# An attention stage between two expert layers: routing moved half a period, K features ahead of Q's, and the Q and K projections read by ScalarE instead of VectorE

## The chip, the cores and the metric

The kernel runs on one core of a Trainium2 chip. The metric is the device time of one execution in microseconds (us); less is better. A core has five engines, each with its own in-order stream of instructions: TensorE (PE in the profile, its weight loads PEld), VectorE (DVE), ScalarE (ACT), GpSimd (POOL) and SyncE (SP, here only DMA issues). They meet through semaphores.

## The reference

Three layers on 8 batches of 512 tokens with 256 features, each on a normalised copy and added back to the stream:

```python
x = x + 0.5 * ffn(layernorm(x), wg, w1, b1, w2, b2)
x = x + attn(layernorm(x), Wq, bq, Wk, bk, Wv, bv, Wo, bo, R)
x = x + 0.5 * ffn(layernorm(x), wg, w1, b1, w2, b2)
```

`attn` is linear attention with 16 heads of 16: q, k and v are projections with bias, a feature map makes `q' = exp(q R - 0.5 |q|^2)` and `k'` likewise (both after a division by 4), and the output is `q' (k'^T v) / (sum(q') + 1e-8)`, projected by Wo with bias bo. `ffn` routes each token to the best of 8 experts (`tokens @ wg`, argmax), gives it a slot in that expert's list by a running count over all tokens (capacity 640), and applies a two-layer ReLU network to the slots.

## The kernel before

Every engine's program is written by hand; the order of the code is the order of execution, and all waits are explicit semaphore counts. Nothing is scheduled by a tool. The first expert layer ends near 321 us of the span, the attention stage runs from there to the last scatter of routed rows near 571 us, and the second expert layer follows.

The attention stage is a software pipeline over the 8 batches. Each engine calls `attend(n, h, r)` for r = 0 to 9 (periods 3 to 6 stand in a hardware loop of two periods each). In period r three batches are in flight: the batch r itself (`early`, r below 8) is normalised, transposed, projected to Q, K and V, and mapped to features; the batch r - 1 (`late`) gets its K'V product, its attention output, the output projection and the sum x2 (`rows`), whose statistics and normalisation for the second layer's routing follow; the batch r - 2 (`placed`) is routed: logits, choice of expert (`route_choose`), count of earlier tokens (`counts`), slot (`route_place`, which ends in `r_idx`), and four indirect DMAs by GpSimd that scatter its rows (`route_scatter`). A period is counted here from the first matmul of the K'V product of its late batch, called kv below, to the next.

Names that the text uses, by the line numbers of the profile. On PE: kv (L759 with `rows_first`), logits (L759 with `wg_hi`, `wg_lo`, 32 products of 8 columns), the attention output, called out (L916), counts (L805 to L809), the Q and K projections (24 matmuls, L759 `wT_hi` on `a_xT_hi`), the transposes of the attention output (L945), V and the output projection y, the features (L968 and L970), `rows_T` (L778, transposes of the routed rows), the kt transposes of K's features (L982) and the token transposes (L895). On VectorE: `norm_stats` (L1225, L1230), the mask that copies the K'V product out of PSUM, `kv` (L1251), the low half of the transposed tokens (L1257), the divided output `o_tok` in `arena` (L1268 to L1276), the Q and K projections read out with their bias (L1289), the shift of the normalisation (L1237), x2 (L1317), the routing's statistics (L1013, L1023) and shift (L1036). On ScalarE: the high half of the transposed tokens (L694), the squares (L708), the normalised tokens (L684), the exponentials of Q (L716) and K (L724), the normalised routed rows (L608), the evacuation of their transposes (L619) and the kt copy of K's features (L731). On GpSimd: the scatter (L526) and the two powers that give 1/sqrt of the variance (L570 for the attention's norm, L510 for the routing's).

PE's `keep_warm` products (L766) compute nothing that is used; the list `WARM_TAIL` sets 7, 8 and 18 of them in period 8.

## Time and profile before

| what | value |
|---|---|
| median of 3 runs | 815.78 us (815.73 to 815.97) |
| the profiled execution's own time | 819.71 us |
| span of the profiled execution | 818.0 us, clock 0.954 |
| PE busy over the span | 727.4 us (89%) |
| VectorE, ScalarE, GpSimd busy | 514.0, 368.7, 272.9 us |

The profiled execution is 3.9 us longer than the median of the unprofiled runs; its span, from the first to the last instruction, is 1.7 us shorter than its own time. All durations below are of that one execution. Times in the trace are counted from the span's start.

### The profile page before, as it was taken

Reading aid. Unit: us, or ns where it says so; the run is one execution under the profiler, and the core shown is the slowest. Engines: PE = TensorE matmul, PEld = TensorE weight load, DVE = VectorE, ACT = ScalarE, POOL = GpSimd, SP = SyncE. Lnnn points to the kernel's source line nnn. Section 1 sums busy time; section 2 is a strip of 40 time slices with the busy share of each in tenths; the row PEclk is TensorE's granted clock in tenths of the full one; section 3 lists DMA queues with packets and bytes.
Section 4 is the critical chain, followed back from the end, with each engine's and each line's share of the span. In section 5 each row is a group of like instructions: output and inputs, shape, how many; then the busy total and the mean of one; then the engine's idle time right before and its main releaser. Section 6 shows DMA issues by size and latency. Waiting matters only on the chain.

```text
span 818.0 us, 15457 instructions
## 1 busy us (share of the span) xinstructions
PE 727.4 (89%) x5695; PEld 544.5 (67%) x5695; DVE 514.0 (63%) x1174; ACT 368.7 (45%) x591; POOL 272.9 (33%) x245
## 2 busy tenths in 40 slices
PE   2457799999999999999999999987999999999993
PEld 2443588787777876466767676763687787777873
DVE  4890467767766763556668666743667767766751
ACT  3740446634743650433543354332545733744550
POOL 3377223451353343001232123224142352343232
PEclk9558799999999999999999999998999999999997
DMA  9972994342432003601220110101332331433000
GB/s 307 334 256 102 312 342 161 103 158 73 142 108 91 31 14 101 209 1 59 72 79 15 52 51 32 43 24 42 115 114 89 127 131 51 142 109 116 8 1 0
DMA packets 63657, 88.21 MB, mean 108 GB/s; under 512 B 5485, under 2 KB 56049, under 8 KB 63416
## 3 DMA queue, kind: packets, MB, share of 16 engines
q1 hardware_dynamic: 56696, 74.05, 27.6%
q0 software_dynamic: 6912, 13.51, 4.8%
q8 instruction: 31, 0.51, 0.3%
q14 instruction: 18, 0.15, 0.1%
HBM read 59.20 MB, written 38.04 MB: 119 GB/s over the span
## 4 chain that ended last, share of the span: by engine, by line
PE 57%; DVE 18%; issue 9%; POOL 7%; ACT 5%; DMA 3%; SPq 0%; POOLq 0%; DVEq 0%; ACTq 0%
PE ps L851 18%; PE ps L865 17%; PE ps L870 9%; PE ps L759 6%; POOL routed L526 4%; DVE w_lo L1164 3%; DVE xs L1149 2%; DVE r_st L1013 2%; DVE arena L1178 1%; PE ps L970 1%; PE ps L968 1%; ACT rows_first L731 1%; DVE arena L1276 1%; ACT r_xn_both L608 1%; ACT r_xn_both L664 1%
## 5 line engine op out<-in xcount | busy, mean ns | idle before, releaser
L664 ACT ACTIVATE arena<-ps,b_cols 128x640 f16<-128x640 f32 x128 | 101.8, 796 | 198.2 <-PE ps L851 114.9
L1178 DVE TENSOR_TENSOR arena<-r_xn_both,arena 128x640 f16<-128x640 f32 x128 | 123.4, 978 | 68.3 <-ACT r_xn_both L664 68.3
L851 PE MATMUL ps<-xT_hi,w_hi 128*128 128x320 f16 x512 | 111.3, 299 | 0.3 <-DVE xT_lo L1172 0.3
L851 PE MATMUL ps<-xT_hi,w_lo 128*128 128x320 f16 x512 | 111.3, 299 | 0.0
L851 PE MATMUL ps<-xT_lo,w_hi 128*128 128x320 f16 x512 | 111.3, 299 | 0.0
L664 ACT ACTIVATE r_xn_both<-ps,b_cols 128x640 f32<-128x640 f32 x128 | 101.2, 791 | 0.0
L865 PE MATMUL ps<-w_hi,arena 128*128 128x256 f16 x640 | 83.0, 273 | 15.6 <-DVE w_lo L1164 12.9
L551 POOL DMA_INDIRECT out_dram<-y_rows,y_idx x40 | 41.3, 1032 | 152.6 <-DVE y_rows L1193 129.5
L551 POOL DMA_INDIRECT x_rows<-y_rows,y_idx x40 | 41.1, 1028 | 153.1 <-DVE y_rows L1193 130.3
L541 POOL TENSOR_SCALAR w_hi<-w_sb 128x1024 f16<-128x1024 f32 x32 | 88.7, 2800 | 0.3
L1187 DVE SCALAR_TENSOR_TENSOR y_b<-ps,b_sb 128x256 f32<-128x256 f32 x80 | 33.9, 424 | 78.7 <-PE ps L870 78.7
L870 PE MATMUL ps<-w_hi,arena 128*128 128x256 f16 x640 | 82.9, 273 | 0.0
L865 PE MATMUL ps<-w_lo,arena 128*128 128x256 f16 x640 | 82.9, 273 | 0.0
L865 PEld LDWEIGHTS ps<-w_hi,arena 128*128 128x128 f16 x640 | 61.4, 98 | 26.3 <-issue 14.9
L526 POOL DMA_INDIRECT routed<-rows,r_idx x32 | 36.8, 1150 | 122.2 <-DVE r_idx L1104 84.8
L865 PEld LDWEIGHTS ps<-w_lo,arena 128*128 128x128 f16 x640 | 62.6, 98 | 7.2
L870 PEld LDWEIGHTS ps<-w_hi,arena 128*128 128x128 f16 x640 | 62.6, 98 | 7.2
L851 PEld LDWEIGHTS ps<-xT_hi,w_hi 128*128 128x128 f16 x512 | 50.0, 98 | 19.6 <-issue 1.0
L851 PEld LDWEIGHTS ps<-xT_hi,w_lo 128*128 128x128 f16 x512 | 50.1, 98 | 19.5
L851 PEld LDWEIGHTS ps<-xT_lo,w_hi 128*128 128x128 f16 x512 | 50.1, 98 | 19.5
L766 PE MATMUL ps<-wT_hi 128*128 128x512 f16 x190 | 49.5, 424 | 5.4 <-POOLq L523 4.2
L1149 DVE TENSOR_SCALAR xs<-xe 128x256 f32<-128x256 f32 x80 | 29.1, 429 | 30.0 <-DMA xe<-routed 30.0
(157 smaller groups left out, 1253.9 us busy)
## 6 DMA issues: line engine op xcount, KB each, us to landing
w_sb<-in_L_ffn_w_dram SPq DMA_DIRECT2D x32, 1024.0 KB, 6.1
routed<-filler SPq DMA_DIRECT2D x2, 5200.0 KB, 28.9
xe<-routed SPq DMA_DIRECT2D x14, 650.0 KB, 4.2
rows_first<-in_L_attn_x_dram SPq DMA_DIRECT2D x8, 512.0 KB, 8.0
out_dram<-rows SPq DMA_DIRECT2D x8, 512.0 KB, 3.1
x<-x_rows SPq DMA_DIRECT2D x7, 512.0 KB, 4.5
b_sb<-in_L_ffn_b_dram SPq DMA_DIRECT2D x1, 1024.0 KB, 14.1
xe<-routed SPq DMA_DIRECT2D x2, 390.0 KB, 3.6
```

The costliest lines, as they stand in the source:

```text
L526: pool.indirect_dma_start(routed[ph], bass.IndirectOffsetOnAxis(ap=route_idx(r)[:, j:j + 1], axis=0), route_rows(r)[:, j, :], None, bounds ...
L541: nc.gpsimd.tensor_scalar(w2_hi[:, i * FM // 2:(i + 1) * FM // 2, :], w2_sb[r % 2][:, i * FM // 2:(i + 1) * FM // 2, :], W_SCALE, None, AL ...
L551: pool.indirect_dma_start(after_ffn[ph], bass.IndirectOffsetOnAxis(ap=y_idx[r % 2][:, s:s + 1], axis=0), y_rows[r % 2][:, s, :], None, bou ...
L664: nc.scalar.activation(dst.rearrange("p (a t) -> p a t", a=2), ps[:, b:b + 2, 0:HALF], ACT.Relu, scale=H_SCALE / W_SCALE, bias=b1_cols[:, ...
L759: mm = nc.tensor.matmul(dst, stationary, moving, start=(i == 0), stop=(i == len(pairs) - 1))
L766: nc.tensor.matmul(ps[:, bank, :], wT_hi[:, 0, 0, 0:P], wT_hi[:, 0, :, :].rearrange("p k d -> p (k d)"), start=True, stop=True)
L851: mm = nc.tensor.matmul(ps[:, b + a, 0:HALF], w_part[:, k, m * P:(m + 1) * P], x_part[:, k, a * HALF:(a + 1) * HALF], start=(k == 0 and i ...
L865: nc.tensor.matmul(ps[:, b, 0:D], hT_hi[:, m, s * P:(s + 1) * P], w_part[:, m, :], start=(m == 0 and w_part is w2_hi), stop=False)
L870: mm = nc.tensor.matmul(ps[:, b, 0:D], hT_lo[:, m, s * P:(s + 1) * P], w2_hi[:, m, :], start=False, stop=(m == FM - 1))
L1149: nc.vector.tensor_scalar(xs[:, s, :], at[:, s, 0:D], at[:, s, RSTD:RSTD + 1], at[:, s, SHIFT:SHIFT + 1], ALU.mult, ALU.add).then_inc(s_xs, 1)
L1178: nc.vector.tensor_tensor(hT_lo[:, m, :], h_full[:, m % 2, :], hT_hi[:, m, :], ALU.subtract).then_inc(s_hlo, 1)
L1187: nc.vector.scalar_tensor_tensor(out=y_b[:, q, :], in0=ps[:, 4 + q, 0:D], scalar=1.0 / (H_SCALE * W_SCALE), in1=b2_sb[:, bass.ds(n - (r // ...
```

## The change

In the attention stage the line numbers of the changed kernel are some 19 to 34 higher than those above. The first list gives the places in PSUM of the second routing's logits and counts: now the columns of banks 2 and 3 that the attention output leaves free. `QK_ORDER` names the four blocks of the projections: 0 and 1 are Q, 2 and 3 are K.

```diff
-        LOGITS, COUNTS = [3, 6], [2, 7]
+        LOGITS, COUNTS = [(3, 0), (2, 3 * (P + NH))], [(2, 0), (3, 3 * (P + NH))]
...
-            return 0 if r < NBAT and r % 2 == 0 else 4
+            return 4 if r < NBAT and r % 2 else 0
+
+        def route_psum(where, r):
+            bank, at = where[r // NBAT]
+            return ps[:, bank, at:at + NJ * E]
...
-        QK_ORDER = [1, 2, 0, 3]
+        QK_ORDER = [2, 3, 1, 0]
...
             def attend(n, h, r):
                 hb = h - 1 if r % 2 == 0 else h
+                if r < NBAT - 1:
+                    norm_rstd(n + 1, h, r + 1)
                 if r >= 2:
                     route_scatter(NBAT + n - 2, NBAT // 2 + h - 1, NBAT + r - 2)
-                if r < NBAT - 1:
-                    norm_rstd(n + 1, h, r + 1)
                 if 1 <= r <= NBAT:
                     route_rstd(NBAT + n - 1, NBAT // 2 + hb, NBAT + r - 1)
...
+            def tokens_T_high(n, h, r):
+                act.wait_ge(s_atp, n + 1)
+                if r >= 1:
+                    act.wait_ge(s_vps, n)
+                for k in range(KD):
+                    nc.scalar.copy(a_xT_hi[:, k, :], ps[:, k, :]).then_inc(s_axhi, 1)
+
+            def square(n, r, i):
+                c = QK_ORDER[i]
+                act.wait_ge(s_qkps, 2 * KD * n + i + 1)
+                if i == 0 and r >= 1:
+                    act.wait_ge(s_fps, 2 * KD * n)
+                nc.scalar.activation(qk[:, c, :], ps[:, 4 + c, :], ACT.Identity, scale=QSCALE / W_SCALE,
+                                     bias=qk_bias[:, c:c + 1]).then_inc(s_qk, 1)
+                nc.scalar.activation(qk2[:, c, :], ps[:, 4 + c, :], ACT.Square, scale=QSCALE / W_SCALE,
+                                     bias=qk_bias[:, c:c + 1]).then_inc(s_qk2, 1)
...
             def attend(n, h, r):
                 early, late, placed = r < NBAT, 1 <= r <= NBAT, r >= 2
+                hn = h if r % 2 == 0 else h + 1
+                if r == 0:
+                    tokens_T_high(0, 0, 0)
+                if placed:
+                    route_evacuate(NBAT + n - 2, h, NBAT + r - 2)
                 if early:
-                    act.wait_ge(s_atp, n + 1)
-                    if r >= 1:
-                        act.wait_ge(s_vps, n)
-                    for k in range(KD):
-                        nc.scalar.copy(a_xT_hi[:, k, :], ps[:, k, :]).then_inc(s_axhi, 1)
+                    square(n, r, 0)
+                    square(n, r, 1)
                 if placed:
                     route_exp(NBAT + n - 2, h, NBAT + r - 2)
                 if late:
...
                 if early:
-                    for i, c in enumerate(QK_ORDER):
-                        act.wait_ge(s_qk, 2 * KD * n + i + 1)
-                        if i == 0 and r >= 1:
-                            act.wait_ge(s_fps, 2 * KD * n)
-                        nc.scalar.activation(qk2[:, c, :], qk[:, c, :], ACT.Square).then_inc(s_qk2, 1)
+                    square(n, r, 2)
+                    square(n, r, 3)
                 if r < NBAT - 1:
                     norm(n + 1, h, r + 1)
                 if early:
-                    for c in range(KD):
-                        act.wait_ge(s_fps, 2 * KD * n + c + 1)
-                        if c == 0 and r >= 2:
-                            act.wait_ge(s_ops, n - 1)
-                        nc.scalar.activation(qf[r % 2][:, c, :], ps[:, 4 + c, :], ACT.Exp).then_inc(s_f, 1)
+                    for i, c in enumerate(QK_ORDER[:KD]):
+                        act.wait_ge(s_fps, 2 * KD * n + i + 1)
+                        if i == 0 and r >= 1:
+                            act.wait_ge(s_ktps, n)
+                        nc.scalar.activation(kf[:, c - KD, :], ps[:, 4 + c, :], ACT.Exp).then_inc(s_f, 1)
                 if late:
                     route_norm(NBAT + n - 1, h, NBAT + r - 1)
                 if early:
-                    for c in range(KD):
-                        act.wait_ge(s_fps, 2 * KD * n + KD + c + 1)
-                        if c == 0 and r >= 1:
-                            act.wait_ge(s_ktps, n)
-                        nc.scalar.activation(kf[:, c, :], ps[:, 4 + KD + c, :], ACT.Exp).then_inc(s_f, 1)
-                if late:
-                    route_evacuate(NBAT + n - 1, h, NBAT + r - 1)
-                if early:
+                    for i, c in enumerate(QK_ORDER[KD:]):
+                        act.wait_ge(s_fps, 2 * KD * n + KD + i + 1)
+                        if i == 0 and r >= 2:
+                            act.wait_ge(s_ops, n - 1)
+                        nc.scalar.activation(qf[r % 2][:, c, :], ps[:, 4 + c, :], ACT.Exp).then_inc(s_f, 1)
...
+                if r < NBAT - 1:
+                    tokens_T_high(n + 1, hn, r + 1)
...
-                if r > NBAT:
-                    pe.wait_ge(s_rxlo, KD * n)
-                elif 2 <= r < NBAT:
+                if 2 <= r < NBAT:
...
+            def tokens_T(n, h, r):
+                if r >= 2:
+                    pe.wait_ge(s_x2, 2 * (n - 1))
...
             def attend(n, h, r):
                 early, late, placed = r < NBAT, 1 <= r <= NBAT, r >= 2
+                hn = h if r % 2 == 0 else h + 1
                 b, rb = n - 1, r - 1
                 if r == 0:
+                    tokens_T(0, 0, 0)
                     keep_warm(7, WARM_X1[1])
...
                 if placed:
-                    logits(NBAT + n - 2, h, NBAT + r - 2)
+                    if early:
+                        pe.wait_ge(s_axlo, KD * (n + 1))
+                    else:
+                        pe.wait_ge(s_x2, 2 * (n - 1))
+                    rows_T(NBAT + n - 2, h, NBAT + r - 2)
                 if late:
                     pe.wait_ge(s_kv, b + 1)
+                    pe.wait_ge(s_f, 2 * KD * (b + 1))
...
                     mm.then_inc(s_ops, 1)
+                if early:
+                    pe.wait_ge(s_axlo, KD * (n + 1))
+                    project(n, r, 0)
+                    project(n, r, 1)
+                if late:
+                    pe.wait_ge(s_o, b + 1)
+                if placed:
+                    logits(NBAT + n - 2, h, NBAT + r - 2)
+                if early:
+                    project(n, r, 2)
+                    project(n, r, 3)
+                if r == NBAT:
+                    keep_warm(5, WARM_TAIL[0])
                 if placed:
                     counts(NBAT + n - 2, h, NBAT + r - 2)
-                if early:
-                    pe.wait_ge(s_axlo, KD * (n + 1))
...
-                if r == NBAT:
-                    keep_warm(5, WARM_TAIL[0])
                 if late:
-                    pe.wait_ge(s_o, b + 1)
...
                     mm.then_inc(s_otp, 1)
                 if early:
+                    if placed:
+                        pe.wait_ge(s_rdl, NBAT + n - 1)
+                        pe.wait_ge(s_req, NBAT + n - 1)
+                        pe.wait_ge(s_rpm, NBAT + n - 1)
...
                 if early:
-                    for c in range(2 * KD):
-                        if c == 0:
-                            pe.wait_ge(s_qk, 2 * KD * (n + 1))
+                    pe.wait_ge(s_qk2, 2 * KD * (n + 1))
+                    for c in QK_ORDER:
...
-                if late:
-                    if early:
-                        pe.wait_ge(s_f, 2 * KD * n + KD)
-                    rows_T(NBAT + b, h, NBAT + rb)
                 if early:
-                    pe.wait_ge(s_f, 2 * KD * (n + 1))
+                    pe.wait_ge(s_f, 2 * KD * n + KD)
...
                     mm.then_inc(s_ktps, 1)
+                if r < NBAT - 1:
+                    tokens_T(n + 1, hn, r + 1)
...
+                if early:
+                    tokens_T_low(n, h, r)
                 if r < NBAT - 1:
                     norm_stats(n + 1, hn, r + 1)
                 if late:
...
-                if early:
-                    for k in range(KD):
...
                 if placed:
-                    route_choose(NBAT + n - 2, h, NBAT + r - 2)
-                    route_seen(NBAT + n - 2, h, NBAT + r - 2)
+                    route_low(NBAT + n - 2, h, NBAT + r - 2)
                 if late:
...
                 if placed:
+                    route_choose(NBAT + n - 2, h, NBAT + r - 2)
+                    route_seen(NBAT + n - 2, h, NBAT + r - 2)
+                if r < NBAT - 1:
+                    norm_shift(n + 1, hn, r + 1)
+                if placed:
                     route_place(NBAT + n - 2, h, NBAT + r - 2)
-                if early:
-                    for i, c in enumerate(QK_ORDER):
-                        dve.wait_ge(s_qkps, 2 * KD * n + i + 1)
...
-                if r < NBAT - 1:
-                    norm_shift(n + 1, hn, r + 1)
                 if late:
...
                     route_shift(NBAT + b, NBAT // 2 + hb, NBAT + rb)
-                    route_low(NBAT + b, NBAT // 2 + hb, NBAT + rb)
```

The order of instructions moves at two places that matter below. The first is VectorE at the end of period 1 and the start of period 2. Before, it goes from the routing's shift to `route_low`, then the statistics of the next batch (BN_STATS and BN_AGGR of `a_st`, `a_mv`), the mask `kv`, and the low half of the tokens:

```order
L1036 SCALAR_TENSOR_TENSOR rows<-r_mv,rows 128x4 [waits s_rrs]
L1030 TENSOR_TENSOR r_xT_lo<-ps,r_xT_hi 128x512 [waits s_rxhi] x2
L1225 BN_STATS a_st<-x_1 128x6 [waits s_ax_odd]
L1225 BN_STATS a_st<-x_1 128x6 x3
L1230 BN_AGGR a_mv<-a_st 128x2 [waits s_ast]
L1230 BN_AGGR a_mv<-a_st 128x2 x3
L1251 TENSOR_TENSOR kv<-ps,same_head 128x2x128 [waits s_ops,s_kvps]
L1257 TENSOR_TENSOR a_xT_lo<-ps,a_xT_hi 128x512 [waits s_axhi] x2
```

And in the changed kernel, from the same shift on:

```order
L1062 SCALAR_TENSOR_TENSOR rows<-r_mv,rows 128x4 [waits s_rrs]
L1269 TENSOR_TENSOR a_xT_lo<-ps,a_xT_hi 128x512 [waits s_axhi] x2
L1251 BN_STATS a_st<-x_1 128x6 [waits s_ax_odd]
L1251 BN_STATS a_st<-x_1 128x6 x3
L1256 BN_AGGR a_mv<-a_st 128x2 [waits s_ast]
L1256 BN_AGGR a_mv<-a_st 128x2 x3
L1285 TENSOR_TENSOR kv<-ps,same_head 128x2x128 [waits s_ops,s_kvps]
L1056 TENSOR_TENSOR r_xT_lo<-ps,r_xT_hi 128x512 [waits s_rxhi] x2
```

The low half of the tokens, which waits for ScalarE's high half, now stands ahead of the statistics, and both stand ahead of the mask; `route_low` went behind it.

The second place is PE in period 8, the first period without a new batch. Before, from the last logits over out and counts to the transposes of the attention output (`ident,arena`):

```order
L759 MATMUL ps<-wg_lo,r_xT_lo 128x8
L916 MATMUL ps<-kv,rows_first 128x136 [waits s_kv]
L916 MATMUL ps<-kv,rows_first 128x136 x7
L805 MATMUL ps<-r_oh,upto 128x32 [waits s_rpm,s_rseen,s_roh]
L806 MATMUL ps<-r_seen,ones_b 128x32
L809 MATMUL ps<-r_oh,ones_b 128x24
L809 MATMUL ps<-r_oh,ones_b 128x16
L809 MATMUL ps<-r_oh,ones_b 128x8
L766 MATMUL ps<-wT_hi 128x512 x7
L945 MATMUL ps<-ident,arena 128x128 [waits s_o]
```

In the changed kernel out is followed by the logits, whose first product now carries the wait for `s_o` (the divided output):

```order
L949 MATMUL ps<-kv,rows_first 128x136 [waits s_f,s_kv]
L949 MATMUL ps<-kv,rows_first 128x136 x7
L778 MATMUL ps<-wg_hi,r_xT_hi 128x8 [waits s_rdl,s_req,s_rxlo,s_o]
L778 MATMUL ps<-wg_lo,r_xT_hi 128x8
L778 MATMUL ps<-wg_hi,r_xT_lo 128x8
```

and the last of these 32 logits by the rest:

```order
L778 MATMUL ps<-wg_lo,r_xT_lo 128x8
L785 MATMUL ps<-wT_hi 128x512 x7
L822 MATMUL ps<-r_oh,upto 128x32 [waits s_rpm,s_rseen,s_roh]
L823 MATMUL ps<-r_seen,ones_b 128x32
L826 MATMUL ps<-r_oh,ones_b 128x24
L826 MATMUL ps<-r_oh,ones_b 128x16
L826 MATMUL ps<-r_oh,ones_b 128x8
L971 MATMUL ps<-ident,arena 128x128 x8
```

The wait for the divided output moved from the transposes ahead of logits, the 7 warming products and counts.

## Rows read from the trace of the kernel before

**Rows 1.** Five stretches: length; PE, PEld, DVE, ACT, POOL busy; granted clock; DMA; GB/s

```profile
351.11:376.92 25.81, 25.00 (x152) 17.19 (x152) 14.96 (x34) 12.55 (x24) 1.21 (x2) 1.00 0.14 42
376.92:403.48 26.56, 26.06 (x189) 18.17 (x189) 18.85 (x59) 12.53 (x25) 7.18 (x8) 1.00 0.19 61
430.95:458.22 27.27, 26.46 (x190) 18.23 (x190) 18.78 (x58) 12.54 (x25) 7.21 (x8) 1.00 0.15 49
512.70:538.87 26.17, 25.00 (x182) 17.29 (x182) 16.75 (x48) 10.65 (x20) 5.96 (x6) 1.00 0.12 42
538.87:556.72 17.85, 15.93 (x134) 10.95 (x134) 9.61 (x38) 1.81 (x5) 5.21 (x6) 1.00 0.17 59
```

**Rows 2.** Timeline of PE, period 4: start, us, line, tiles, idle before

```profile
430.95 2.05 PE L759 MATMUL ps<-rows_first 128*128 128x128 f32 x16 [0.23 <-ACT rows_first L731]
...
432.84 0.17 PE L759 MATMUL ps<-wg_hi,r_xT_hi 128*128 128x8 f16 x1
...
433.65 2.10 PE L916 MATMUL ps<-kv,rows_first 128*128 128x136 f32 x16
...
454.08 1.41 PE L778 MATMUL ps<-ident,r_xn_both 128*128 128x128 f32 x8
456.02 1.09 PE L982 MATMUL ps<-ident,arena 128*128 128x128 f32 x8 [0.52 <-ACT arena L724]
```

**Rows 3.** Timeline of VectorE, period 4: the norm's shift and its wait

```profile
447.72 0.16 DVE L1237 SCALAR_TENSOR_TENSOR a_rs<-a_mv,a_rs 128x4 f32<-128x4 f32 x1 [1.29 <-POOL a_rs L570]
```

**Rows 4.** Timeline: token halves and statistics in periods 0 and 4, mask in period 1

```profile
329.97 1.07 ACT L694 CAST a_xT_hi<-ps 128x512 f16<-128x512 f32 x2 [0.53 <-PE ps L895]
330.59 1.29 DVE L1257 TENSOR_TENSOR a_xT_lo<-ps,a_xT_hi 128x512 f16<-128x512 f32 x2 [1.41 <-ACT a_xT_hi L694]
...
353.20 0.42 DVE L1251 TENSOR_TENSOR kv<-ps,same_head 128x256 f32<-128x256 f32 x1 [6.16 <-PE ps L759]
353.68 2.12 PE L916 MATMUL ps<-kv,rows_first 128*128 128x136 f32 x16 [0.52 <-DVE kv L1251]
...
430.42 1.39 DVE L1225 BATCH_NORM_STATS2 a_st<-x 128x6 f32<-128x256 f32 x4
430.80 1.08 ACT L694 CAST a_xT_hi<-ps 128x512 f16<-128x512 f32 x2
431.96 0.38 DVE L1230 BATCH_NORM_AGGREGATE a_mv<-a_st 128x2 f32<-128x6 f32 x4 [0.15 <-DVE a_st L1225]
```

**Rows 5.** Timeline of PE, ends of periods 0 and 7

```profile
347.21 1.02 PE L970 MATMUL ps<-arena,minus_half_head 128*128 128x512 f32 x2
348.92 1.09 PE L982 MATMUL ps<-ident,arena 128*128 128x128 f32 x8 [0.69 <-ACT arena L724]
...
535.75 1.04 PE L778 MATMUL ps<-ident,r_xn_both 128*128 128x128 f32 x8
536.63 1.07 PE L982 MATMUL ps<-ident,arena 128*128 128x128 f32 x8
```

**Rows 6.** Timeline of VectorE, periods 1 and 7: divided output, x2, routing shift

```profile
356.81 1.35 DVE L1276 TENSOR_TENSOR arena<-ps,zr 128x384 f32<-128x384 f32 x3
...
529.08 0.69 DVE L1317 SCALAR_TENSOR_TENSOR rows<-ps,rows_first 128x512 f32<-128x512 f32 x1 [0.47 <-PE ps L759]
...
533.09 0.17 DVE L1036 SCALAR_TENSOR_TENSOR rows<-r_mv,rows 128x4 f32<-128x4 f32 x1 [1.44 <-POOL rows L510]
```

**Rows 7.** Timeline of PE, period 8

```profile
543.63 1.67 PE L766 MATMUL ps<-wT_hi 128*128 128x512 f16 x7
546.08 1.09 PE L945 MATMUL ps<-ident,arena 128*128 128x128 f32 x8 [0.78 <-DVE arena L1276]
```

**Rows 8.** ScalarE reading PSUM: an exponential in period 4; ReLU groups of the page

```profile
450.85 0.60 ACT L716 ACTIVATE rows_first<-ps 128x512 f32<-128x512 f32 x1 [0.38 <-PE ps L970]
...
L664 ACT ACTIVATE r_xn_both<-ps,b_cols 128x640 f32<-128x640 f32 x128 | 101.2, 791 | 0.0
```

**Rows 9.** Granted clock and busy times in a stretch after the stage's last y

```profile
562.00:564.00 2.00, 0.29 (x5) 0.21 (x5) 1.72 (x12) 1.68 (x3) 0.00 (x0) 0.51 0.01 4
```

More of the change, by code:

```diff
@@ L1238, in norm_shift, with tokens_T_low @@
                                                in1=a_rs[:, :, 1:2], op0=ALU.mult, op1=ALU.mult).then_inc(s_ash, 1)
+            def tokens_T_low(n, h, r):
+                for k in range(KD):
+                    dve.wait_ge(s_axhi, KD * n + k + 1)
+                    nc.vector.tensor_tensor(a_xT_lo[:, k, :], ps[:, k, :], a_xT_hi[:, k, :],
+                                            ALU.subtract).then_inc(s_axlo, 1)
             def attend(n, h, r):
@@ L1253, in attend @@
                                             ALU.mult).then_inc(s_kv, 1)
-                if early:
-                    for k in range(KD):
-                        dve.wait_ge(s_axhi, KD * n + k + 1)
-                        nc.vector.tensor_tensor(a_xT_lo[:, k, :], ps[:, k, :], a_xT_hi[:, k, :],
-                                                ALU.subtract).then_inc(s_axlo, 1)
                 if placed:
-                    route_choose(NBAT + n - 2, h, NBAT + r - 2)
-                    route_seen(NBAT + n - 2, h, NBAT + r - 2)
+                    route_low(NBAT + n - 2, h, NBAT + r - 2)
                 if late:
```

49 lines of the change are left out of this document (17 added, 32 removed).

## The prediction, made before the changed kernel ran

> **What bounds the kernel now.** I read first the busy time by stretches, with each stretch cut from one kv to the next. In period 4 PE is busy 26.46 of 27.27 us, VectorE 18.78, ScalarE 12.54 [rows 1]. PE sets the pace, and a change to the other engines pays only by closing PE's holes or by shortening a chain at either end of the stage. The periods are 25.81 us (period 1), 26.56 (2), 27.27 (4) and 26.17 (7) long; periods 3 to 6 run from 403.48 to 512.70, 109.22 us, 27.3 each [rows 1].
>
> Then PE's timeline of one period, for its holes. From kv to out (the attention output) it is 433.65 - 430.95 = 2.70 us: kv takes 1.89, the logits 0.81. From out to the end of the features, where `rows_T` starts, it is 454.08 - 433.65 = 20.43 us without a hole worth naming. From there to the kt transposes it is 1.94 us, of which 8 transposes need 0.88, as period 7 shows (535.75 to 536.63). From the kt transposes to the next kv it is 458.22 - 456.02 = 2.20 us, because kv waits for ScalarE's kt copy [rows 1, 2, 5]. So 2.70 + 20.43 + 1.94 + 2.20 = 27.27, and the hole that can be closed in a period is 1.94 - 0.88, about 1.1 us. Its cause shows on VectorE: the norm's shift at 447.72 waits for GpSimd's power, which comes after the scatter, and x2, the routing's statistics and the normalised routed rows queue behind it [rows 3]. Period 7 has no next batch to normalise and no such hole.
>
> **The change, part by part.** I rebuild a period from the same four pieces. The new order of PE is kv, `rows_T`, out, K's two projections, logits, Q's two, counts, and the rest as before.
>
> *kv to out.* PE needs 1.89 + 0.88 = 2.77 us for kv and `rows_T`. But out needs the mask, and on VectorE the mask now stands behind the tokens' low half and the statistics of the next batch. VectorE can't run ahead: the low half waits for ScalarE's high half, which follows the kt copy that also releases kv. The high half starts 0.15 us before kv (430.80 against 430.95). The low half starts 0.62 us after the high half's start and takes 1.29. The statistics take 431.96 + 0.38 - 430.42 = 1.92. From the mask's start to out it is 0.48 us [rows 2, 4]. Sum: -0.15 + 0.62 + 1.29 + 1.92 + 0.48 = 4.16; where VectorE's operations follow each other their records overlap by 0.05 to 0.1 us, twice here, so I take 4.02. PE stands idle for 4.02 - 2.77 = 1.25 us in each of periods 2 to 6. Before, the statistics were done while kv ran, and the low half came behind the mask.
>
> *out to the end of the features.* The same work plus the logits: 20.43 + 0.81 = 21.24. The logits wait for the divided output, which is ready 356.81 + 1.35 - 353.68 = 4.48 us after out's start; out and 12 products of 0.215 us (7 take 1.67 with their end, or 1.5 of PE's time) need 2.1 + 2.6 = 4.7, so that wait is just covered, with 0.2 us to spare [rows 4, 6, 7].
>
> *Features to kt transposes.* Nothing: `rows_T` is gone from there and K's features come first, so K's exponentials run under Q's. Gain 1.94 us in period 4.
>
> *kt transposes to kv.* 2.20 as before, if ScalarE comes to the kt copy in time. Ahead of it now stand the normalised routed rows and Q's exponentials. In period 7, where the shift doesn't hold x2 up, the routing's shift ends 533.26 - 529.08 = 4.18 us after the second x2 starts [rows 6]. The features are the last 8 x 0.86 of the 21.24 us (a record of 1.02 less the 0.16 by which it overlaps the next, as 535.75 + 1.04 does 536.63 [rows 5]), so they start at 18.4 after kv, and x2's second half, right behind y's end, at 18.6. This puts the shift at 22.8, the normalised rows (2.1 us) at 24.9 and Q's exponentials (1.2 us) at 26.1; the kt transposes end at 26.3. The cover is some 0.2 us thick.
>
> *The work that went from VectorE to ScalarE.* Eight reads of PSUM a period at 128x512 with a bias. No row shows this form. An exponential of that size without bias takes 0.60 us, and the ReLU with bias at 128x640 takes 0.79 [rows 8]; I take 0.70, being nearer in form to the second. K's four run under the logits and Q's projections. Q's four lie behind the evacuation of the attention output, whose transposes start at 4.02 + 2.1 (out) + 5.2 (24 products) + 1.0 (logits, counts) = 12.3 after kv and which is over 2.2 us later, at 14.5. With 0.60 to 0.79 each they end at 16.9 to 17.7, before the features at 18.4: nothing on PE's path, at either end. VectorE loses 4 x 0.75 us of work that no one waited for.
> The Trainium skill (ScalarE: Activation LUTs, "Rules for kernel authors") speaks against such a move: additions and products belong on VectorE. Its "What ACT_TABLE_LOAD costs" would price one read with a bias pointer at about 0.71 us (and the 128x640 one at 0.81, near the row's 0.79), and the sum would be the same by it.
>
> *GpSimd.* The norm's power goes ahead of the scatter, so x2 no longer queues behind it. The scatter still stands ahead of the routing's power and now starts later: counts end at 12.3, the slot about 1 us later, and even with all of GpSimd's 7.2 us of a period behind it the scatter is over at 20.6 [rows 1]. The routing's statistics end 1.44 us before the shift starts, at 21.2 [rows 6]: hidden, by 0.6 us.
>
> **The sum.** A steady period becomes 4.02 + 21.24 + 2.20 = 27.4 to 27.5. Period 2: 27.4 - 26.56 = +0.85. Periods 3 to 6: 4 x 27.43 - 109.22 = +0.5. Period 7 has no statistics, so out follows `rows_T` at 2.77: 2.77 + 21.24 + 2.20 = 26.2, no change. Period 1 has neither logits nor `rows_T`: 4.02 + 20.2 + 2.2 = 26.4 against 25.81, +0.6. Period 0 gains the wait for K's exponential: the features end at 348.07 and the kt transposes began at 348.92, -0.85 [rows 1, 5] (347.21 + 1.02 - 0.16 = 348.07).
>
> Period 8 is at the head of the last chain (attention output, y, x2, the last routing, the last scatter, the second expert layer). There the 7 warming products ran under the division of the output: transposes at 546.08, 7.21 us after kv [rows 1, 7]. Now out starts at 2.77, the divided output is ready at 2.77 + 4.48 = 7.25, and only then come the logits (0.81), the 7 products (1.5) and counts (under 0.2): the transposes start near 9.7, +2.5. Nothing behind makes it up, since each step from there to the last scatter waits for the one before it.
>
> Together -0.85 + 0.6 + 0.85 + 0.5 + 0 + 2.5 = +3.6 us. The profiled execution took 819.71 us and would take 823.3; the median of the timed runs lies 3.9 us below it, 815.78, and becomes 819.4.
>
> **The rivals.**
> The first is the other side: *the mask is not late*. If the mask were ready as `rows_T` ends, every period would be 2.77 + 21.24 + 2.2 = 26.2: period 1 -0.8, period 2 -0.4, periods 3 to 6 -4.4, with -0.85 and +2.5 a sum of -4.0, 811.8 us. For it speaks that PE's holes are released by DVE and ACT and that VectorE becomes 3 us a period emptier; against it the order of VectorE's program. It decides where the statistics end 1.25 us sooner after kv than summed above.
>
> The second is *no change that shows*: the bound on the mask is too high by 0.3 us in six periods (VectorE's overlaps) and the tail loses 1.5 rather than 2.5; +0.8, 816.6. The rows give both sums with little slack, so I hold it the weaker.
>
> The third is *the thin cover breaks*: x2 or the routing's shift comes 0.5 us later than in period 7, ScalarE's Q exponentials hold the kt copy, and each of six periods loses 0.3 to 0.5 more: 821.2 to 822.4.
>
> The fourth is *the clock*. TensorE's granted clock was 1.00 (2.4 GHz) in all periods and 0.51 (1.2 GHz) at 562 to 564, after a stretch in which PE mostly waited [rows 1, 9]. In period 8 PE now waits 2.3 us for the divided output in one piece, where it was busy with warming products. If the clock fell there, 7 products, transposes and y (1.5 + 0.9 + 2.6) would take up to twice as long, +2.5 to +5: 822 to 824. Against it: PE stood idle 1.17 us before the kv of period 8 and the clock stayed. The Trainium skill (TensorE: Matmul & The Clock Gate, "The HAM clock gate") says that the clock follows how busy TensorE has been of late; by that rule this hole is where to look.
>
> **How the numbers follow.** Forecast 0.60; mask not late 0.13; no change that shows 0.14; thin cover 0.08; clock 0.05. A difference under 0.2% (1.6 us) is about what a measurement of this kernel can't tell from none. The forecast's own range, from the mask's start (3.9 to 4.2) and the tail (2.0 to 2.7), is 818.0 to 820.5, slower; a twentieth of it may fall under the bound. Slower: 0.57 + 0.13 = 0.70; same 0.17; faster 0.13. The range, 815.4 to 821.8, reaches over the second case and half of the third, and leaves out the first rival and the clock.
>
> **What would show it.** Right: in periods 2 to 6 out waits for VectorE's mask by 1.1 to 1.4 us and starts 3.9 to 4.2 after kv; no wait of the kt transposes for an exponential; periods of 27.3 to 27.6; in period 8 the transposes near 9.7 us after kv, with logits waiting for the divided output some 2.3 us. Wrong: out within 3 us of kv, or kv waiting for a kt copy that itself waits behind Q's exponentials, or a clock below 1.00 before the last y.

## The result and the profile after

The changed kernel takes 822.0 us (median of 8 runs, 819.47 to 824.8), the kernel before beside it 815.99 (8 runs, 815.73 to 817.69): a ratio of 1.0071, 95% interval 1.0052 to 1.0091, +6.0 us where +3.6 was forecast. It is slower; the median lies 0.2 us above the range's upper end, and within it (821.6) if the ratio is applied to the 815.78 that the forecast started from. Run once more, unedited, it took 822.11 against 817.33 (ratio 1.0061, 1.0047 to 1.0074).

The two profiled executions can't be compared by their spans. The changed kernel's took 819.47 us, its span is 817.7, and it is the fastest of its eight; that of before took 819.71, reached the attention stage 4.35 us later (first statistics at 323.71 against 319.36) and ran part of period 0 at a clock of 0.50. So I compare stage by stage, each cut at the start of kv as in [rows 1]. (The shift of the line numbers by 19 to 34 holds for PE and most of VectorE; the low half is L1269 instead of L1257, and lines of ScalarE and GpSimd moved by other amounts, L694 to L696 and L526 to L530.) These are the periods 1, 2, 4, 7 and the stretch from the last kv to the last routing's index in the changed kernel (length; PE, PEld, DVE, ACT, POOL busy; granted clock; DMA; GB/s):

```profile
344.36:370.59 26.23, 24.09 (x145) 16.34 (x145) 12.39 (x35) 14.22 (x26) 2.42 (x4) 1.00 0.13 41
370.59:397.79 27.20, 25.93 (x190) 18.11 (x190) 16.05 (x53) 15.52 (x29) 7.06 (x8) 1.00 0.19 59
425.22:452.59 27.37, 26.13 (x189) 18.14 (x189) 16.07 (x53) 15.52 (x29) 6.97 (x8) 1.00 0.16 50
507.41:533.30 25.89, 24.79 (x181) 17.18 (x182) 14.44 (x44) 13.52 (x24) 5.86 (x6) 1.00 0.12 42
533.30:562.59 29.29, 21.36 (x187) 14.67 (x187) 14.17 (x56) 7.25 (x14) 5.19 (x6) 0.88 0.11 37
```

VectorE is 2.7 us emptier in period 4 than in [rows 1], ScalarE 3.0 us fuller, and the period is 0.1 us longer. PE is idle for 1.24 us of it (27.37 - 26.13), where it was 0.81, and in another place. Its timeline in period 4, answering to [rows 2]:

```profile
425.22 2.05 PE L778 MATMUL ps<-rows_first 128*128 128x128 f32 x16 [0.23 <-ACT rows_first L748]
427.11 1.09 PE L795 MATMUL ps<-ident,r_xn_both 128*128 128x128 f32 x8
429.19 2.12 PE L949 MATMUL ps<-kv,rows_first 128*128 128x136 f32 x16 [0.99 <-DVE kv L1285]
...
449.60 1.02 PE L998 MATMUL ps<-arena,minus_half_head 128*128 128x512 f32 x2
450.45 1.04 PE L1006 MATMUL ps<-ident,arena 128*128 128x128 f32 x8
```

The 0.52 us of wait in front of the kt transposes is gone; they follow the last features. Out now waits 0.99 us for VectorE's mask. VectorE in the same place shows why, as [rows 4] let one expect: low half, statistics, and only then the mask.

```profile
425.69 1.29 DVE L1269 TENSOR_TENSOR a_xT_lo<-ps,a_xT_hi 128x512 f16<-128x512 f32 x2 [5.09 <-ACT a_xT_hi L696]
426.89 1.40 DVE L1251 BATCH_NORM_STATS2 a_st<-x 128x6 f32<-128x256 f32 x4
428.44 0.38 DVE L1256 BATCH_NORM_AGGREGATE a_mv<-a_st 128x2 f32<-128x6 f32 x4 [0.15 <-DVE a_st L1251]
428.74 0.39 DVE L1285 TENSOR_TENSOR kv<-ps,same_head 128x256 f32<-128x256 f32 x1
```

Period 8, PE, answering to [rows 7]: the hole of 2.42 us in front of the logits, then the 7 warming products and the transposes.

```profile
536.06 2.02 PE L949 MATMUL ps<-kv,rows_first 128*128 128x136 f32 x16
540.50 0.18 PE L778 MATMUL ps<-wg_hi,r_xT_hi 128*128 128x8 f16 x1 [2.42 <-DVE arena L1304]
...
541.32 2.62 PE L785 MATMUL ps<-wT_hi 128*128 128x512 f16 x7
543.74 0.23 PE L822 MATMUL ps<-r_oh,upto 128*128 128x32 bf16 x1
...
543.91 1.74 PE L971 MATMUL ps<-ident,arena 128*128 128x128 f32 x8
```

The products take 2.62 us instead of 1.67 and the transposes 1.74 instead of 1.09. The granted clock (the number behind PE's busy time) says why: behind the hole it falls to 0.50, which is 1.2 GHz, as it did in [rows 9] elsewhere.

```profile
538.00:540.00 2.00, 0.08 (x1) 1.00 0.00 0
540.00:542.00 2.00, 1.50 (x35) 0.97 0.00 0
542.00:544.00 2.00, 2.00 (x11) 0.50 0.00 0
544.00:546.00 2.00, 2.00 (x14) 0.68 0.00 0
```

The last routing's index is written 29.29 us after the last kv (562.59 - 533.30). In the kernel before it was 25.17 (564.04 - 538.87), as this row of VectorE there shows:

```profile
564.04 0.16 DVE L1104 SCALAR_TENSOR_TENSOR r_idx<-r_slot,r_over 128x4 int32<-128x4 f32 x1
```

Piece by piece, in us over the kernel before. Period 0 runs from the first statistics to the first kv; its length before (25.96) is taken from `before_hole` below, whose order is the same up to period 8 and whose clock was 1.00.

| piece | forecast | changed | changed again | both holes filled |
|---|---|---|---|---|
| period 0 | -0.85 | -0.96 | -0.88 | -0.98 |
| period 1 | +0.6 | +0.42 | +2.10 | +0.42 |
| period 2 | +0.85 | +0.64 | +0.63 | +0.63 |
| periods 3 to 6 | +0.5 | +0.40 | +0.41 | +0.44 |
| period 7 | 0 | -0.28 | -0.27 | -0.27 |
| last kv to last index | +2.5 | +4.12 | +2.48 | +2.46 |
| behind the index | 0 | +1.15 | 0 | 0 |
| sum | +3.6 | +5.5 | +4.5 | +2.7 |

The line "behind the index" is the second expert layer: in the first profile the clock was low near its start too (0.75 at 574 to 578), which lengthened the way from the index to the first hidden product from 15.15 to 15.90 and the rest by 0.4.

### The profile page after: what moved, and what is told of

It is laid out like the page before. It is cut to its first block, busy times and chain, and to the rows that moved or that the text cites. A ratio compares the mean times of both kernels' runs of the same rounds, so it can differ in the third digit from the quotient of the medians.

```text
span 817.7 us, 15424 instructions
## 1 busy us (share of the span) xinstructions
PE 726.6 (89%) x5695; PEld 545.0 (67%) x5695; DVE 490.9 (60%) x1142; ACT 392.4 (48%) x623; POOL 271.2 (33%) x245
## 3 DMA queue, kind: packets, MB, share of 16 engines
q1 hardware_dynamic: 56696, 74.05, 27.4%
## 4 chain that ended last, share of the span: by engine, by line
PE 68%; DVE 15%; issue 7%; POOL 3%; ACT 3%; DMA 2%; SPq 0%; POOLq 0%; DVEq 0%; ACTq 0%
PE ps L882 17%; PE ps L868 17%; PE ps L778 12%; PE ps L887 9%; PE ps L997 3%; PE ps L998 3%; DVE w_lo L1190 3%; DVE xs L1175 2%; POOL routed L530 2%; PE ps L949 2%; DVE arena L1204 1%; DVE a_st L1251 1%; DVE r_st L1039 1%; PE ps L971 1%; ACT r_xn_both L668 1%
## 5 line engine op out<-in xcount | busy, mean ns | idle before, releaser
L1204 DVE TENSOR_TENSOR arena<-r_xn_both,arena 128x640 f16<-128x640 f32 x128 | 121.1, 959 | 69.7 <-ACT r_xn_both L668 69.7
L530 POOL DMA_INDIRECT routed<-rows,r_idx x32 | 35.4, 1108 | 98.0 <-DVE r_idx L1130 72.0
```

Source lines behind the costliest of these rows:

```text
L530: pool.indirect_dma_start(routed[ph], bass.IndirectOffsetOnAxis(ap=route_idx(r)[:, j:j + 1], axis=0), route_rows(r)[:, j, :], None, bounds ...
L1204: nc.vector.tensor_tensor(hT_lo[:, m, :], h_full[:, m % 2, :], hT_hi[:, m, :], ALU.subtract).then_inc(s_hlo, 1)
```

## The experiments

Each kernel was timed against the kernel before on the same chip; ratios go by the runs of that comparison, in which the kernel before had a median of 817.28, 818.05 or 817.33 us.

**What is in period 8's loss?** Three edits: the products ahead of the wait, the hole alone in the kernel before, and the hole filled.

```diff
 warm_early
+                if r == NBAT:
+                    keep_warm(5, WARM_TAIL[0])
                 if late:
                     pe.wait_ge(s_o, b + 1)
...
-                if r == NBAT:
-                    keep_warm(5, WARM_TAIL[0])
```

> The changed kernel with the 7 warming products of period 8 put back ahead of the wait for the divided output, so that they run under the division; logits and counts stay behind it. Theory 1 (the loss beyond the forecast is TensorE's clock, which falls in period 8 in the hole in front of the logits): the products' 1.5 us leave the path and the clock stays at 1.00 until the output transposes, which start near 8.2 us after kv instead of 10.6; with the transposes at full clock (1.1 instead of 1.74 us) 2.5 to 4 us come back, 818 to 819.5 us, and the runs lie within 2 us of each other. Theory 2 (the loss beyond the forecast is in the steady periods, whose stall is longer in most executions than in the profiled one): only the 1.5 us come back, 820.5, and the runs spread over 5 us as before.

Measured 821.44 us, ratio 1.0050 (1.0035 to 1.0066). Both theories missed: the transposes start 9.49 us after kv, not 8.2, and the clock fell all the same.

```profile
541.85 1.67 PE L785 MATMUL ps<-wT_hi 128*128 128x512 f16 x7
544.44 0.18 PE L778 MATMUL ps<-wg_hi,r_xT_hi 128*128 128x8 f16 x1 [0.91 <-DVE arena L1304]
...
546.58 0.21 PE L822 MATMUL ps<-r_oh,upto 128*128 128x32 bf16 x1 [1.18 <-DVE r_oh L1087]
...
546.73 1.95 PE L971 MATMUL ps<-ident,arena 128*128 128x128 f32 x8
```

The products did run under the division, and the wait for it fell from 2.42 to 0.91. But behind the logits they had covered another wait, 1.18 us for VectorE's choice (r_oh), without which counts can't start; the transposes stand behind counts. Of the 1.5 us moved, 0.2 came back: the transposes start at 9.49 here and at 9.66 in `hole_filled` below, where the products stand behind the logits and the clock stayed up.

```diff
 before_hole (from the kernel before)
+                if late:
+                    pe.wait_ge(s_o, b + 1)
                 if r == NBAT:
                     keep_warm(5, WARM_TAIL[0])
                 if late:
-                    pe.wait_ge(s_o, b + 1)
```

> The kernel before with one edit: in period 8 the 7 warming products stand behind the wait for the divided output instead of ahead of it, so that PE has a hole of some 2.5 us there, as the changed kernel has. Theory 1 (the hole lets the clock fall): 1.5 us for the products and 1 to 3 us more for what runs at the lower clock behind them, 818 to 820 us, a granted clock near 0.5 in some stretch from 546 to 552, and runs that spread by 3 us or more. Theory 2 (the hole costs only its length): 817.2, runs within 2 us, clock 1.00 up to the last y.

Measured 821.14 us, ratio 1.0043 (1.0026 to 1.0060), about +3.5 us for work of 1.5 us. The index comes 28.27 us after kv, +3.10. The runs spread over 1.6 us only, as the second theory had it, and the time lies 1.1 us above the first theory's 820; but 821.14 is far from the second's 817.2, and the clock decides for the first:

```profile
544.00:546.00 2.00, 0.94 (x4) 0.96 0.00 0
546.00:548.00 2.00, 2.00 (x8) 0.50 0.00 0
548.00:550.00 2.00, 2.00 (x11) 0.69 0.24 87
```

```diff
 hole_filled
+                if r == NBAT:
+                    keep_warm(5, 11)
                 if late:
                     pe.wait_ge(s_o, b + 1)
```

> The changed kernel with 11 more warming products in period 8, ahead of the wait for the divided output, so that the hole of 2.4 us in front of the logits is filled with work that no one needs; the order of everything else, the 7 products behind the logits included, is as it was. Theory 1 (what period 8 loses beyond the forecast is the lower clock that follows the hole): the clock stays at 1.00 to the last y, the 7 products take 1.67 us and the transposes 1.1, the transposes start 9.5 to 9.9 us after kv, and from kv to the last routing's index it is 27.4 to 27.8 us instead of 29.0 to 29.3: 1.5 us back. Theory 2 (the loss is in what waits for what): the index stays near 29 us after kv, whatever the clock does.

Measured 820.33 us, ratio 1.0028 (1.0017 to 1.0039). PE in period 8:

```profile
541.21 2.54 PE L785 MATMUL ps<-wT_hi 128*128 128x512 f16 x11
...
544.61 1.67 PE L785 MATMUL ps<-wT_hi 128*128 128x512 f16 x7
546.12 0.18 PE L822 MATMUL ps<-r_oh,upto 128*128 128x32 bf16 x1
...
546.25 1.07 PE L973 MATMUL ps<-ident,arena 128*128 128x128 f32 x8
```

Theory 1 held in each number: clock 1.00 throughout, transposes 9.66 us after kv (546.25 - 536.59), the index 27.60 after it. So the forecast's +2.5 is the length of the chain (27.60 - 25.17 = 2.43), and 29.29 - 27.60 = 1.7 us were the clock. This profile, like that of `warm_early`, showed something else: its period 1 was 27.90 us long instead of 26.23.

**Does the clock fall in period 1 as well?**

> The changed kernel once more, unedited. From its five variants so far: the mask's wait in period 1 is 1.91 us long (1.0 in the later periods), and the clock fell behind it in two of four profiles (period 1 was 27.9 us long there, 26.23 otherwise); behind the hole of period 8 it fell in every profile that has that hole. If the clock is the rest of the loss, this run shows period 1 at 26.2 or 27.9 and nothing between, periods 3 to 6 at 27.4, the index of the last routing 29.0 to 29.3 us after kv, and 820 to 822.5 us where the kernel before has 816 to 818 (ratio 1.004 to 1.007). If the steady periods vary from execution to execution, they differ here by 0.1 us or more from 27.43, 27.37, 27.45 and 27.37.

Measured 822.11 us, as above. The steady periods repeat to 0.02 us (27.44, 27.38, 27.44, 27.37). Period 1 is 27.91 us, and now it is period 8 that came through. Out of period 1 first, then the clock around it and in period 8:

```profile
352.56 2.72 PE L949 MATMUL ps<-kv,rows_first 128*128 128x136 f32 x16 [1.91 <-DVE kv L1285]
```

```profile
350.00:352.00 2.00, 0.65 (x6) 1.00 0.00 0
352.00:354.00 2.00, 1.44 (x12) 0.98 0.04 8
354.00:356.00 2.00, 2.00 (x9) 0.50 0.00 0
356.00:358.00 2.00, 2.00 (x8) 0.66 0.00 0
...
544.00:546.00 2.00, 0.00 (x0) 1.00 0.00 0
546.00:548.00 2.00, 1.58 (x36) 1.00 0.00 0
548.00:550.00 2.00, 2.00 (x20) 1.00 0.00 0
```

Period 1 has no rows_T to fill the time from kv to out, so the late mask makes a hole of 1.91 us there, not 1.0. The expectation that period 8's hole always lowers the clock missed: PE did nothing from 544 to 546, and the clock stayed at 1.00.

```diff
 both_holes_filled
                     mm.then_inc(s_kvps, 1)
+                if r == 1:
+                    keep_warm(7, 8)
...
+                if r == NBAT:
+                    keep_warm(5, 11)
                 if late:
                     pe.wait_ge(s_o, b + 1)
```

> The changed kernel with both holes filled by products that no one needs: 8 between kv and out of period 1, where the mask is late by 1.91 us, and 11 ahead of the wait for the divided output in period 8. No wait is taken away. If the clock is what the holes cost beyond their length: period 1 26.2 to 26.3 us, clock 1.00 in periods 1 to 8, the index 27.6 us after the last kv, a ratio to the kernel before of 1.002 to 1.004, and a spread of the runs of 2 us or less. If period 1 still comes out at 27.9 in places, its clock doesn't hang on this hole, and the spread stays at 3 to 5 us.

Measured 819.7 us (818.43 to 820.6), ratio 1.0032 (1.0019 to 1.0045). Periods 1 and 8 came as expected (26.23; index at 27.63), the sum of the pieces is +2.7 us, and the ratio says +2.6. On the same chip the unedited kernel had 1.0061 (1.0047 to 1.0074): 19 products that nobody needs made it 2.4 us faster. The spread is 2.2 us, about what was expected. The timed runs don't part the two holes, though: `hole_filled`, with period 1's hole open, has 1.0028 (1.0017 to 1.0039), no more than this kernel. What period 1's hole costs is read from the profiles alone.

**The mask.** VectorE's order:

```diff
 mask_first
-                if r < NBAT - 1:
-                    norm_stats(n + 1, hn, r + 1)
                 if late:
                     dve.wait_ge(s_kvps, b + 1)
...
                                             ALU.mult).then_inc(s_kv, 1)
+                if r < NBAT - 1:
+                    norm_stats(n + 1, hn, r + 1)
```

> The changed kernel with VectorE's mask moved ahead of the next batch's statistics (tokens' low half, mask, statistics). Theory 1 (each of periods 1 to 6 loses 1.0 to 1.25 us to this order, the rest of the loss is period 8): out starts 2.8 us after kv, six periods of 26.1 to 26.3, 6 to 7 us back, 815 to 816, as fast as the kernel before, with the wide spread of period 8 kept. Theory 2 (the stall is longer in most executions): more than 8 us back, below 814. A third way: the statistics' 1.9 us, now ahead of the routed rows' low half and of the division, make the divided output late, the logits wait for it, and at most half comes back: 818 to 819.

Measured 817.79 us, ratio 1.0006 (0.9993 to 1.0019), 4.5 to 5.3 us less than the changed kernel (by its two ratios), between the first theory's 816 and the third way's 818. Out follows 2.8 us after kv in all periods, but period 4 is 26.68 us, not 26.2: half of the stall came back as a wait of the logits, since the statistics now delay the division (the third way). In period 8 the hole of 2.42 us is still open, and the clock fell behind it.

```profile
428.43 2.02 PE L949 MATMUL ps<-kv,rows_first 128*128 128x136 f32 x16
433.62 0.17 PE L778 MATMUL ps<-wg_hi,r_xT_hi 128*128 128x8 f16 x1 [0.58 <-DVE arena L1304]
```

Both edits of `mask_first` and `warm_early` in one kernel:

> Both edits together: mask ahead of the statistics, and the 7 warming products under the division. Theory 1: 6 to 7 us plus 2.5 to 4 us from the changed kernel's 822, so 811.5 to 813.5, faster than the kernel before, runs within 2 us. Theory 2: below 813 as well, but the runs keep a spread of 5 us. Third way (the division late): 815 to 816.

Measured 816.69 us, ratio 0.9988 (0.9976 to 1.0000): 3 to 5 us above what was expected, for the two reasons found since (the division late, counts waiting for the choice; transposes 9.48 us after kv, the clock at 0.52 from 542 to 544).

**Period 8 in another order.**

```diff
 tail_reordered
+            if where is LOGITS and r == 2 * NBAT - 2:
+                bank, at = 6, 0
...
+                if r == NBAT:
+                    logits(NBAT + n - 2, h, NBAT + r - 2)
+                    keep_warm(5, WARM_TAIL[0])
                 if late:
                     pe.wait_ge(s_o, b + 1)
-                if placed:
+                if placed and r != NBAT:
                     logits(NBAT + n - 2, h, NBAT + r - 2)
...
                     mm.then_inc(s_otp, 1)
+                if r == NBAT:
+                    counts(NBAT + n - 2, h, NBAT + r - 2)
...
                                                 ALU.subtract).then_inc(s_olo, 1)
+                if r == NBAT:
+                    route_place(NBAT + n - 2, h, NBAT + r - 2)
```

At their old places the products, counts and the placing of the routed rows are left out in period 8 (not shown).

> The changed kernel with period 8 alone put in another order: its logits write a PSUM bank of their own and stand ahead of the wait for the divided output, the 7 warming products behind them, then the output transposes, then counts; VectorE places the routed rows behind the output's low half. The mask is left late. Forecast's tail term: the transposes again start near 7.3 us after kv, the index comes 25.2 to 25.6 us after it, as in the kernel before (25.17), so 3.5 to 4 us come back and what is left over the kernel before is the mask: 816 to 818. If the clock falls in period 8 here too, only some 2 us come back.

Measured 820.09 us, ratio 1.0027 (1.0011 to 1.0043), 2 us above what was expected. The transposes start 7.25 us after kv and the clock stays up to the last y, but the index comes at 26.62 instead of 25.2 to 25.6. GpSimd has the missing 1.4 us: the routed rows are placed 3 us later than before (behind the output's low half), so the scatter's last DMA ends (553.53 + 0.97) when the last routing's statistics (552.68 + 0.38) have been ready for 1.4 us, and the power queues behind it.

```profile
552.68 0.38 DVE L1054 BATCH_NORM_AGGREGATE r_mv<-r_st 128x2 f32<-128x6 f32 x4
...
549.62 1.04 POOL L532 DMA_INDIRECT routed<-rows,r_idx  x1 [17.10 <-DVE r_idx L1135]
...
553.53 0.97 POOL L532 DMA_INDIRECT routed<-rows,r_idx  x1 [0.30 <-issue]
554.51 0.22 POOL L514 TENSOR_TENSOR r_mv<-r_mv,eps 128x4 f32<-128x4 f32 x1
```

The next kernel keeps this and moves VectorE's statistics behind the division:

```diff
 stats_late_tail_reordered (on top of tail_reordered)
-                if r < NBAT - 1:
-                    norm_stats(n + 1, hn, r + 1)
                 if late:
                     dve.wait_ge(s_kvps, b + 1)
...
                     ins.then_inc(s_o, 1)
+                if r < NBAT - 1:
+                    norm_stats(n + 1, hn, r + 1)
```

> The same order in period 8, and in every period VectorE does the mask right behind the tokens' low half and the next batch's statistics only behind the division of the output, so that neither out nor the division stands behind them. Out 2.8 us after kv, no wait of the logits for the divided output, six periods of 26.0 to 26.2, 8 us less than the changed kernel up to period 8 and 3.5 to 4 less in it: 810 to 812 us, a ratio to the kernel before of 0.993 to 0.995. Rival: the statistics in front of the routing's choice make counts, the scatter or GpSimd's power late, the output transposes or x2 wait, and the periods stay at 26.6 or more: 813 to 815.

Measured 811.93 us, ratio 0.9918 (0.9905 to 0.9930). The periods are as expected; PE is busy 25.87 of 26.12 us:

```profile
425.06:451.18 26.12, 25.87 (x190) 18.11 (x190) 16.18 (x53) 15.52 (x29) 6.97 (x8) 1.00 0.16 52
```

Then GpSimd's order in period 8:

```diff
 scatter_behind_power (on top of stats_late_tail_reordered)
-                if r >= 2:
+                if r >= 2 and r != NBAT:
                     route_scatter(NBAT + n - 2, NBAT // 2 + h - 1, NBAT + r - 2)
                 if 1 <= r <= NBAT:
                     route_rstd(NBAT + n - 1, NBAT // 2 + hb, NBAT + r - 1)
+                if r == NBAT:
+                    route_scatter(NBAT + n - 2, NBAT // 2 + h - 1, NBAT + r - 2)
```

> The fastest kernel so far (mask behind the low half, statistics behind the division, period 8 reordered) with one more edit: in period 8 GpSimd does the power for the last routing ahead of the scatter of the routing before it, and not behind it. There the power stood 1.4 us behind that scatter, which starts 3 us later than in the kernel before. If that is the whole of what period 8 still loses, the index comes 25.2 to 25.4 us after kv instead of 26.6 to 26.9, 1.4 us come back: 810 to 811, a ratio of 0.989 to 0.991. If the last routing's scatter, queued behind the moved one, starts late, nothing comes back.

Measured 809.04 us, ratio 0.9903 (0.9889 to 0.9918), the index 25.19 us after kv, as before the change. This version beats both kernels.

```diff
 warm_start_too (on top of scatter_behind_power)
-        WARM_ROUTED, WARM_SLOTS, WARM_X1, WARM_TAIL = [60, 36], 6, [40, 9], [7, 8, 18, 9]
+        WARM_ROUTED, WARM_SLOTS, WARM_X1, WARM_TAIL = [60, 36], 6, [48, 9], [7, 8, 18, 9]
```

> The same with 8 more warming products ahead of the first batch's transposes, in the 2 us before them in which PE is idle. In half of the profiles, of either kernel, the clock is at 0.5 there and period 0 takes 1.4 to 1.8 us longer. If the products keep it at 1.00: from the first statistics to kv of period 1 always 25.0 us, 0.5 to 0.8 us less in the median, and less spread. If they are in the way of the transposes, period 0 becomes longer by as much as they reach into it, up to 1.7 us.

Measured 809.07 us, ratio 0.9899 (0.9886 to 0.9912). Inconclusive: period 0 takes 25.03 us, but it took 24.97 without the edit as well. The low clock there (period 0 of 26.4 to 27.4 us) showed in 3 of the other 13 profiles, not in half of them as the expectation says.

**ScalarE's reads alone**, in the kernel before:

```diff
 before_scalar_reads
-                        dve.wait_ge(s_qkps, 2 * KD * n + i + 1)
...
-                        nc.vector.tensor_scalar(qk[:, c, :], ps[:, 4 + c, :], QSCALE / W_SCALE, qk_bias[:, c:c + 1],
...
+                        nc.scalar.activation(qk[:, c, :], ps[:, 4 + c, :], ACT.Identity, scale=QSCALE / W_SCALE,
...
+                        nc.scalar.activation(qk2[:, c, :], ps[:, 4 + c, :], ACT.Square, scale=QSCALE / W_SCALE,
```

PE's order stays, but its features now wait for all four squares at once, as in the changed kernel.

> The kernel before with one part of the change alone: ScalarE, not VectorE, reads the Q and K projections (with bias, and squared), all eight reads ahead of the evacuation of the attention output; no order on PE is changed. By the forecast this is hidden at both ends: periods of 26.5 to 27.5 as before, within 0.2% of the kernel before (815.5 to 818 where that has 817). Rival 1: VectorE, 3 us a period emptier, releases the shift of the norm or x2 sooner, 1 us a period comes back, 808 to 811. Rival 2: ScalarE is late with the evacuation of the output, y and x2 slide, 818.5 to 822.

Measured 816.69 us against 818.05, ratio 0.9981 (0.9971 to 0.9991): 1.5 us faster, a little, and just within the 0.2% expected. Periods 3 to 6 alternate between 26.65 and 27.20 us. Neither end of ScalarE's work shows, and rival 1's way is taken only in every second period; the last section says where.

## Why the prediction came out as it did

*kv to out.* Right in place and size: 3.96 to 4.05 us in periods 1 to 6 where 4.02 was worked out, by the mask, and `mask_first` took that wait away. The profile shows the wait as 0.99 to 1.05 us in periods 2 to 6, less than the 1.1 to 1.4 named as a sign, because it is counted from the end of the record of `rows_T`, 2.98 us after kv (427.11 + 1.09 - 425.22), and not from 2.77; by the forecast's count it is 1.2 to 1.3. The changed kernel's four steady periods are 27.4 us each, as forecast.

*out to the features, features to kt transposes.* Right up to period 7: the logits of the changed kernel find PE idle for 0.02 us at most, and the kt transposes don't wait. That the cover of the logits was thin also showed: delay the division a little, as `mask_first` did, and 0.58 us of wait appear.

*kt transposes to kv.* 2.14 us (2.20 forecast). The third rival, the thin cover, did not come.

*ScalarE's reads.* A read takes 0.69 us, median of 32 (0.70 taken). By the fixed and per-element times that the Trainium skill states (ScalarE: Activation LUTs, "What ACT_TABLE_LOAD costs") one such read is 0.71, an estimate, and the trace agrees to 0.02. That nobody on PE's path gains by VectorE's lighter load was off by 1.2 us over seven periods in the kernel before. In the changed kernel the power stands ahead of the scatter, so the same gain should not arise there; no run shows that by itself.

*Periods 0, 1, 2 and 7* were each 0.1 to 0.3 us better than forecast, together 0.8.

*Period 8* is the term that was mis-sized. Its chain is as forecast: transposes 9.66 us after kv and +2.43 where the clock stays up. But "the clock" was only the fourth rival, with a chance of 0.05 and against it the argument that 1.17 us of idle had not lowered it. The hole here is twice that, and the clock fell in 5 of the 6 profiles that have it open, in one piece or in two. A fall made the stretch from kv to the index 1.4 to 1.7 us longer where the hole was in one piece, and by an estimate (27.60 less the 0.17 saved) some 0.9 and 1.2 where it was in two. The forecast named a clock below 1.00 before the last y as a sign of its being wrong, and the changed kernel's first profile shows that sign. The forecast also took the clock to be 1.00 in all periods of the kernel before, where period 0 had it at 0.50 from 330 to 333. And it did not look at the mask's wait in period 1 as such a hole. That wait is 1.91 us long (1.05 at most in the others), and the clock fell behind it in 3 of 5 profiles, at 1.67 us each; with that hole filled, or the mask early, in none of 6. By these shares the clock costs some 2.2 us (an estimate: 3 of 5 at 1.67 and 5 of 6 at about 1.4), which is most of the gap between +2.7 and the measured +5 to +6.

The rival named the cause and its 822 to 824 touches the measured 822.0, but not by its own sum: it put +2.5 to +5 on period 8 alone, where a fall cost 1.7 at most, and had nothing for period 1. The forecast's nearness is in part luck as well, since the 0.8 us that the periods 0, 1, 2 and 7 came out better hid a part of the clock's cost. Which of two equal holes is followed by a fall was not settled; no difference was found in the profiles before the hole.

The Trainium skill (TensorE: Matmul & The Clock Gate, "The HAM clock gate") says that the clock is set by how busy PE has recently been. The trace agrees as far as it goes: every fall named here stands behind a stretch of idle PE, and where the stretch was filled no fall came behind it; but not each such stretch is followed by a fall.

## What to carry to other kernels

Cut the pipeline at one event per period and rebuild the period from pieces: that gave each period up to the seventh within 0.3 us where the clock stayed up. Then price a new hole on PE twice, by its length and by what runs behind it at half the clock, and look for every such hole, not only for the one on the last chain. Filler work that covers one wait may uncover the next where it came from; and a step moved behind another engine's work needs a look at the engine after it, here GpSimd, whose scatter stood in the way once its index came 3 us later.

## What the runs showed of the hardware

GpSimd's indirect DMA takes 0.97 us to issue, but one of the four of a scatter often takes 1.5 to 2.0. In the kernel before it was the fourth, in each of periods 3 to 6; with VectorE's reads gone the fourth was long in periods 4 and 6 only. Two fourth DMAs of `before_scalar_reads`, in neighbouring periods (3 and 4), and next to each of them VectorE's addition of two SBUF tiles (xb):

```profile
415.75 0.97 POOL L526 DMA_INDIRECT routed<-rows,r_idx  x1 [0.30 <-issue]
...
415.85 1.22 DVE L1294 TENSOR_TENSOR rows_first<-x,bo_sb 128x1024 f32<-128x1024 f32 x1
...
442.13 1.22 DVE L1294 TENSOR_TENSOR rows_first<-x,bo_sb 128x1024 f32<-128x1024 f32 x1
...
442.26 1.92 POOL L526 DMA_INDIRECT routed<-rows,r_idx  x1 [0.30 <-issue]
```

The DMA issued 0.10 us ahead of the addition took 0.97; the one issued 0.13 behind its start took 1.92. So it goes throughout: in five profiles, every DMA issued 0.05 to 0.53 us behind the start of this addition, 26 of them, ended 2.05 to 2.07 us after that start (442.26 + 1.92 - 442.13 = 2.05), which is the addition's 1.1 us and then the 0.97 of an undisturbed one; those issued ahead of it or long after, up to the scatter of period 8, took 0.97 to 1.06. No run moved the addition by itself. The power, the norm's shift, x2 and the normalised rows followed this DMA in the kernel before [rows 3], so in `before_scalar_reads` a period was 0.55 us shorter or longer by who came first. The Trainium skill (SBUF — State Buffer, "Who interferes with whom") says that an operation of VectorE with two inputs in SBUF contends with a GpSimd instruction that reads SBUF, and that the order of issue decides which of the two waits. The trace agrees: 0.97 against 1.92. The same section infers that such an addition leaves the issue of a DMA alone; for the indirect DMA here the measurement says otherwise.
